# Gathering the experts' rows by a sorted table of tokens instead of scattering them into slots

### What is the reference?

```python
# B, S, C = 8, 256, 256 -> T = 2048 tokens; E = 8 experts; F = 1024; TOP_K = 2
x = x + xattn(layernorm(x), ctx, ctx, mask, ...)       # 16 heads of 64, 120 keys
z = layernorm(x).reshape(-1, 256)
probs = softmax(z @ Wg)                                # (2048, 8)
vals, idx = top_k(probs, 2)
weights = vals / (sum(vals) + 1e-9)
cw = zeros((T, E)).at[arange(T)[:, None], idx].set(weights)
y = einsum('tef,efh->teh', silu(einsum('th,ehf->tef', z, W1) + b1), W2) + b2
out = einsum('te,teh->th', cw, y)
out = out + 0.1 * (silu(z @ Ws1 + bs1) @ Ws2 + bs2)
x = x + out
```

### What was edited?

The rows of all tokens are stored to DRAM in their own order (`rows_d`, and one row of padding behind them). From each chosen pair's `place` (block and lane) one-hot matrices are made, and 32 matmuls give a table `sorted_i` of the token that stands at each lane of each block, with the padding row where nobody does. GpSimd gathers the blocks by that table, 15 ahead and the others in the expert stage. The fill, the 32 scatters and the block loads are gone. `prefix` comes earlier, VectorE's first `shared_sum` later. The narrow slots come one wide slot earlier, so that a wide slot is last; the transposition of the second rows comes after the first unit of the first slot; the last store of the shared result is ScalarE's, and the final wait SyncE's.

```diff
-        if w >= 3 and w % 2:
-            SEQ.append((False, (w - 3) // 2))
+        if w >= 2 and w % 2 == 0:
+            SEQ.append((False, w // 2 - 1))
...
+        lanes = sb("lanes", [P, CHOSEN, P], BF16, so)              # CHOSEN = 32
+        at_block = sb("at_block", [P, CHOSEN, NBLK], F32, so)      # NBLK = 39
+        who = sb("who", [P, CHOSEN, 2 * NBLK], BF16, so)
...
+        SORT_AT = 2 * NF + 4
...
-                sp.dma_start(slots.rearrange("(b p) n -> p b n", p=P), padrow[:, :].rearrange("p (a n) -> p a n", a=1)
-                             .broadcast_to([P, NBLK, ROW])).then_inc(s["padded"], 16)
+                sp.dma_start(rows_d[B * S:, :], padrow[0:1, :]).then_inc(s["padded"], 16)
...
+                sp.wait_ge(s["ln2"], TILES)
+                sp.wait_ge(s["gates"], 1)
+                sp.dma_start(rows_d[0:B * S, :].rearrange("(t p) n -> p t n", p=P), xrows[:, :, :]).then_inc(s["rows_out"], 16)
                 store(0)
...
-                sp.wait_ge(s["scat"], 2 * TILES * 16)
-                for q in range(AHEAD):
-                    sp.dma_start(xs[:, q, :], slots[ROWS[q] * P:(ROWS[q] + 1) * P, :]).then_inc(xs_in[q], 16)
+                sp.wait_ge(s["hp"], G * NF)
+                load_w1(sp, 2)
...
-                sp.wait_ge(s["hp"], G * NF)
-                load_w1(sp, 2)
                 sp.wait_ge(s["yp"], G * GT)
-                store(3)
+                load_w1n(sp, 0)
...
                     if e == 1:
-                        load_w1n(sp, 0)
                         load_w2n(sp, 0)
                         load_w1n(sp, 1)
...
-                pool.wait_ge(s["placed"], 1)
-                pool.wait_ge(s["half"], 2)
+                def gather(q):
+                    nc.gpsimd.indirect_dma_start(
+                        out=xs[:, q % XU, :], out_offset=None, in_=rows_d,
+                        in_offset=bass.IndirectOffsetOnAxis(ap=sorted_i[:, ROWS[q]:ROWS[q] + 1].bitcast(U32), axis=0)).then_inc(xs_in[q % XU], 16)
+
+                pool.wait_ge(s["rows_out"], 16)
                 pool.wait_ge(s["padded"], 16)
-                for t in range(TILES):
-                    for c in range(2):
-                        nc.gpsimd.indirect_dma_start(
-                            out=slots, out_offset=bass.IndirectOffsetOnAxis(ap=place[:, c, t:t + 1].bitcast(U32), axis=0),
-                            in_=xrows[:, t, :], in_offset=None).then_inc(s["scat"], 16)
+                pool.wait_ge(s["sorted_s"], 1)
+                for q in range(XU):                                 # XU = 15
+                    gather(q)
...
+                    for q in range(XU, NBLK):                       # in the loop over slots n
+                        if SLOT_OF[q - XU] == n - 1:
+                            gather(q)
...
+                for i, (op, n) in enumerate(((ALU.arith_shift_right, 7), (ALU.bitwise_and, P - 1))):
+                    link(nc.vector.tensor_scalar(split_i[:, i, :], place[:, :], n, None, op))
+                link(nc.vector.tensor_copy(split_f[:, :, :], split_i[:, :, :]))
+                numbers = lambda n: blockno[:, 0:n].rearrange("p (a e) -> p a e", a=1).broadcast_to([P, CHOSEN, n])
+                link(nc.vector.tensor_tensor(at_block[:, :, :], over(split_f[:, 0, :], NBLK), numbers(NBLK), ALU.is_equal))
+                for c in range(2):
+                    q = slice(c * TILES, (c + 1) * TILES)
+                    for i in range(2):
+                        nc.vector.tensor_tensor(who[:, q, i * NBLK:(i + 1) * NBLK], at_block[:, q, :], over(tokens[:, i, :], NBLK), ALU.mult).then_inc(s["who_s"], 1)
+                nc.vector.tensor_tensor(lanes[:, :, :], over(split_f[:, 1, :], P), numbers(P), ALU.is_equal).then_inc(s["who_s"], 1)
+
+                def sort_out():
+                    dve.wait_ge(s["table_p"], 1)
+                    v = bank_m[:, 2 * TE:2 * TE + 2 * NBLK].rearrange("p (j b) -> p j b", j=2)
+                    link(nc.vector.tensor_scalar(table[:, :], v[:, 0, :], float(P), float(NOBODY), ALU.mult, ALU.add))
+                    link(nc.vector.tensor_tensor(table[:, :], table[:, :], v[:, 1, :], ALU.add))
+                    nc.vector.tensor_copy(sorted_i[:, :], table[:, :]).then_inc(s["sorted_s"], 1)
...
                         if n >= POOL_LO:
                             hidden_lo(n)
+                        if n == SORT_AT:
+                            sort_out()
...
                         if i == 0:
-                            dve.wait_ge(s["outst"], 16 * G)
+                            dve.wait_ge(s["outst"], 16 * (G - 1))
+                        if i == UNIT0[1]:
+                            dve.wait_ge(s["outst_last"], 16)
...
                 rows_t(0)                                           # ScalarE
+                act.wait_ge(s["ysum"], G * GT)
+                act.dma_start(out_v[:, (G - 1) * GT:, :], xall[:, (G - 1) * GT:, :]).then_inc(s["outst_last"], 16)
                 silu(0)                                             # its second unit now has rows_t(1) ahead of it
                 next_loads(0)
-                rows_t(1)
...
+                        if g == 0 and f == NF - 2:                  # TensorE, down(0)
+                            prefix()
...
+                def sort():
+                    pe.wait_ge(s["who_s"], 5)
+                    for i in range(CHOSEN):
+                        last = nc.tensor.matmul(bank_m[:, 2 * TE:2 * TE + 2 * NBLK], lanes[:, i, :], who[:, i, :], start=i == 0, stop=i == CHOSEN - 1)
+                    last.then_inc(s["table_p"], 1)
...
                 for n in range(G * NF):
                     if n:
                         up(n)
+                    if n == SORT_AT:
+                        sort()
...
-                    if n == NF + 1:
-                        prefix()
...
                         last.then_inc(s["g1"], 1)                   # expert_up
+                        if n == 0 and u == 0:
+                            rows_t(1)
...
                 expert_up(0)
-                rows_t(1)
```

More of the change, by code:

```diff
@@ L46, in xattn_moe_kernel @@
     NOBODY = B * S
+    CHOSEN = 2 * TILES
     ROW = C + 9
@@ L117, in xattn_moe_kernel @@
         ebi = sb("ebi", [P, 2, NS], I32)
+        sorted_i = sb("sorted_i", [P, NBLK], I32)
         lg = sb("lg", [P, TILES, NE], F32)
@@ L136, in xattn_moe_kernel @@
         onesb = sb("onesb", [P, P], BF16)
-        iotas = sb("iotas", [P, NE + TILES + NBLK], I32)
+        iotas = sb("iotas", [P, NE + TILES + P], I32)
         ones8 = sb("ones8", [P, NE], F32)
@@ L142, in xattn_moe_kernel @@
         STEPS = NF // W2_PART
-        AHEAD = 8
         NPIECES = NE * NF * C // CW
@@ L148, in xattn_moe_kernel @@
         w2s = nc.dram_tensor("w2s", (2 * NE * P, NF * C), F32, kind="Internal").ap()
-        slots = nc.dram_tensor("slots", (NBLK * P, ROW), F32, kind="Internal").ap()
+        rows_d = nc.dram_tensor("rows_d", (B * S + 1, ROW), F32, kind="Internal").ap()
         z = ExitStack()
@@ L181, in xattn_moe_kernel @@
         am = ExitStack()
+        so = ExitStack()
+        lanes = sb("lanes", [P, CHOSEN, P], BF16, so)
+        at_block = sb("at_block", [P, CHOSEN, NBLK], F32, so)
+        who = sb("who", [P, CHOSEN, 2 * NBLK], BF16, so)
+        so.close()
         xs = sb("xs", [P, XU, ROW], F32, am)
@@ L191, in xattn_moe_kernel @@
         falling = sb("falling", [P, NE], F32, ro)
-        blockno = sb("blockno", [P, NBLK], F32, ro)
+        blockno = sb("blockno", [P, P], F32, ro)
         cnti = sb("cnti", [P, NE], I32, ro)
@@ L199, in xattn_moe_kernel @@
         ebf = sb("ebf", [P, NS], F32, ro)
-        place = sb("place", [P, 2, TILES], I32, ro)
+        place = sb("place", [P, CHOSEN], I32, ro)
+        split_i = sb("split_i", [P, 2, CHOSEN], I32, ro)
+        split_f = sb("split_f", [P, 2, CHOSEN], F32, ro)
+        tokens_i = sb("tokens_i", [P, 2, TILES], I32, ro)
+        tokens = sb("tokens", [P, 2, TILES], F32, ro)
+        table = sb("table", [P, NBLK], F32, ro)
         ro.close()
@@ L219, in xattn_moe_kernel @@
                    sc mx ex rc nrm tp pt pv a_hi a_lo wo_d x2 ln2 dv_st dv_ag dv_rs dv_ms dv_nb
-                   ztp z_hi z_lo lg2 l2_s lgt lgc xb2 ws1_in ws2_in ws1_hi ws1_lo ws2_hi ws2_lo hp silu h_hi h_lo_pool h_lo_dve yp half ysum outst
-                   rexp rdve rpre scat placed ebready b2in we_in0 we_in1 we_ready xsT_p xsT_h xsT_l w1_hi w1_lo w2n_in g1 b1_c hsilu hh_hi_s hh_lo_s g2w p_in0 p_in1 p_hi p_lo p_hi_out p_lo_out g2 yadd yw_s added nopped""".split()
+                   ztp z_hi z_lo lg2 l2_s lgt lgc xb2 ws1_in ws2_in ws1_hi ws1_lo ws2_hi ws2_lo hp silu h_hi h_lo_pool h_lo_dve yp half ysum outst outst_last
+                   rexp rdve rpre gates rows_out who_s table_p sorted_s placed ebready b2in we_in0 we_in1 we_ready xsT_p xsT_h xsT_l w1_hi w1_lo w2n_in g1 b1_c hsilu hh_hi_s hh_lo_s g2w p_in0 p_in1 p_hi p_lo p_hi_out p_lo_out g2 yadd yw_s added nopped""".split()
         s = {n: sem(n) for n in names}
```

(54 more changed lines are left out.)

### What does the profiler show before the change?

How to read it: one execution, slowest core, us unless ns; L and a number is a source line. 1 busy time by engine, 2 the same in 40 slices (tenths; PEclk the granted TensorE clock), 3 DMA queues, 4 the chain that set the end, 5 groups by cost and what they waited for, 6 DMA issues and landing times.

```text
span 663.1 us, 13266 instructions
## 1 busy us (share of the span) xinstructions
PE 613.1 (92%) x4679; PEld 542.5 (82%) x4679; DVE 351.2 (53%) x724; ACT 373.0 (56%) x1036; POOL 306.8 (46%) x340
## 2 busy tenths in 40 slices
PE   7999999999999999999984599899999999999992
PEld 6777787678767966789862488899999999999992
DVE  4676446743775266657933041755555464646440
ACT  4778428752785187473343063665848475667540
POOL 4975618862887187462577400042331414233223
PEclk9999999999999999999996599799999999999997
DMA  8892433445335524000074137998898989897141
GB/s 269 246 243 65 117 125 128 144 144 162 113 120 182 169 100 132 1 0 33 1 260 160 66 98 229 297 355 241 245 313 221 333 250 309 269 283 264 23 139 16
DMA packets 65804, 113.81 MB, mean 172 GB/s; under 512 B 8684, under 2 KB 39180, under 8 KB 63820
## 3 DMA queue, kind: packets, MB, share of 16 engines
q1 hardware_dynamic: 46716, 68.17, 33.6%
q10 hardware_dynamic: 11776, 35.99, 14.6%
q0 software_dynamic: 7248, 8.81, 6.7%
HBM read 80.24 MB, written 33.62 MB: 172 GB/s over the span
## 4 chain that ended last, share of the span: by engine, by line
PE 70%; ACT 9%; issue 7%; DVE 6%; POOL 5%; DMA 1%; ACTq 0%; DVEq 0%; POOLq 0%
ACT pr L1043 7%; PE bank_s L291 4%; PE bank_t L292 4%; PE bank_t L291 4%; PE bank_t L293 4%; PE bank_s L293 4%; PE bank_s L292 4%; PE bank_s L1529 4%; PE bank_q L291 4%; PE bank_q L292 4%; PE bank_q L293 4%; PE bank_m L291 3%; PE bank_m L292 3%; PE bank_m L293 3%; PE bank_k L292 3%
## 5 line engine op out<-in xcount | busy, mean ns | idle before, releaser
L1043 ACT ACTIVATE pr<-bank_s,nmax 128x120 f32<-128x120 f32 x256 | 88.5, 372 | 42.8 <-DVE nmax L651 42.4
L579 POOL TENSOR_TENSOR nop<-nop 128x1 f32<-128x1 f32 x39 | 16.3, 418 | 202.2 <-DVE yw L971 199.8
L955 DVE TENSOR_TENSOR hh_lo<-hbT,hh_hi 128x512 fp32r<-128x512 f32 x78 | 53.7, 692 | 71.7 <-ACT hh_hi L1168 56.6
L475 POOL TENSOR_TENSOR pr<-pr,rsum 128x480 f32<-128x480 f32 x64 | 62.8, 989 | 62.3 <-DVE rsum L655 61.9
L1165 ACT ACTIVATE hbT<-bank_s,b_col 128x256 f32<-128x256 f32 (+1 forms) x120 | 42.7, 421 | 74.4 <-issue 31.5
L580 POOL DMA_INDIRECT out_dram<-yw,xs x39 | 61.9, 1587 | 8.0 <-POOL nop L579 7.3
L1131 ACT ACTIVATE xg<-bank_s,bias_t 128x512 f32<-128x512 f32 x32 | 22.0, 689 | 60.3 <-PE bank_s L293 50.3
L1043 ACT ACTIVATION_READ_ACCUMULATOR pr<-bank_s,nmax 128x1 f32 x256 | 55.6, 217 | 0.0
L1168 ACT ACTIVATE hh_hi<-hbT 128x512 fp32r<-128x512 f32 x78 | 49.3, 632 | 2.5
L1022 ACT ACTIVATE qh<-bank_q,bias_t 128x512 f32<-128x512 f32 x32 | 22.6, 706 | 42.4 <-PE bank_q L293 42.4
L651 DVE TENSOR_REDUCE nmax<-bank_s 128x4 f32<-128x480 f32 x64 | 38.9, 650 | 7.3 <-PE bank_s L1300 6.6
(11 more groups left out here) (353 smaller groups left out, 2163.1 us busy)
## 6 DMA issues: line engine op xcount, KB each, us to landing
praw<-in_L_ffn_W SPq DMA_DIRECT2D x32, 256.0 KB, 2.8
w2s<-zg_hi SPq DMA_DIRECT2D x32, 256.0 KB, 3.6
w2s<-zg_lo SPq DMA_DIRECT2D x32, 256.0 KB, 3.8
aT_hi<-w2s SPq DMA_DIRECT2D x32, 256.0 KB
aT_lo<-w2s SPq DMA_DIRECT2D x32, 256.0 KB
w2n_hi<-w2s ACTq DMA_DIRECT2D x6, 1024.0 KB
w2n_lo<-w2s ACTq DMA_DIRECT2D x6, 1024.0 KB
slots<-padrow SPq DMA_DIRECT2D x1, 5167.5 KB, 24.4
```

The costliest lines, as they stand in the source:

```text
L475: nc.gpsimd.tensor_tensor(pt, pt, rsum[:, n % 2, h, :].rearrange("p (t a) -> p t a", a=1).broadcast_to([P, GT, SK]), ALU.mult).then_inc(s[ ...
L955: nc.vector.tensor_tensor(hh_lo[:, n % 2, u, :], hbT[:, i % 4, :], hh_hi[:, n % 2, u, :].bitcast(F32), ALU.subtract).then_inc(s["hh_lo_s"], 1)
L1043: last = nc.scalar.activation(pr[:, n % 2, h, t, :], bank_s[h][:, t * SK:(t + 1) * SK], ACT.Exp, bias=nmax[st], accum_out=ssum[st])
```

### How long did it take before?

| what | before |
|---|---|
| median of 3 runs (lowest to highest) | 663.87 us (662.81 to 664.03) |
| profiled execution, its own time | 664.87 us |
| its span | 663.1 us |
| PE busy | 613.1 us, 92% |
| ACT, DVE, POOL busy | 373.0, 351.2, 306.8 us |
| granted TensorE clock over the span | 0.967 |
| granted clock, 355 to 380 us | 0.50 |
| granted clock, 415 to 420 us; 420 to 425 us | 0.50; 0.82 |
| `slots<-padrow`, the fill | 5167.5 KB, issued at 23.7 us, 24.4 us to landing |

### Faster or slower?

New time over old: 0.9639, so faster.

| | before | after |
|---|---|---|
| median of 8 runs (lowest to highest) | 662.59 us (661.59 to 664.03) | 638.80 us (637.91 to 639.76) |
| ratio, 95% interval | | 0.9639 (0.9625 to 0.9653) |
| profiled execution, its own time; span | 664.87; 663.1 us | 638.95; 637.0 us |
| granted clock over the span | 0.967 | 0.989 |

The two profiled spans differ by 26.1 us, the medians by 23.8 us; the profiled execution of before lay 2.3 us above its median.

The account below looks back on a forecast made before the run. The prediction took TensorE to set the time almost everywhere, except where the change acts. Its terms summed as 663.9 - 29 + 6 + 4 + 1 - 6 - 1.4 = 638.5 us, range 629 to 652 us.

Parts of the forecast that it names:

- run of scatters gone: Third down projection and late ups before it: dropping GpSimd's 32 scatters, which starve other engines, saves about 29 us.
- run of 15 gathers added: GpSimd's burst of 15 gathers, about 19 us long, should cost little since starvation set in some 20 us late: 6 us.
- VectorE's new work on the path: Comparisons and products ahead of the third group's hidden_lo operations: up to 11 us, 4 us of it on the path.
- 32 small matmuls of the sort: Sorting on TensorE was put at 1 to 2 us, entered in the sum as 1 us.
- beginning of the expert stage: Copying the second rows before the second unit avoids TensorE's 3.27 us wait and the half clock after it: about 6 us saved.
- last block: At the end a wide slot comes last, so its last scatter need not wait for its neighbour's landing: about 1.4 us less.
- The fill of `slots` with padding rows costs nothing: The fill overlaps attention and was claimed to cost nothing visible, so it has no term in the sum.
- ran short of instructions: While GpSimd issues the 32 scatters, 330.6 to 373 us, the other engines lack instructions; the scatter costs about 29 us.

Follow-up runs that it names:

- run 5: Not a label of a run: the words stand in "after TensorE had run 5 matmuls in 5 us", where "run" is a verb, about the kernel before.

### Why was the prediction right, and which of its terms were mis-sized?

**The main cause.** The kernel before issued 32 indirect transfers from GpSimd without a break, one per 1.27 us for 42 us, while the shared expert ran. From about 10 us into that run instructions of the other engines came late, and from 350 us on, 20 us into it, TensorE ran about one matmul per microsecond. Its third down projection took 37.4 us instead of 11.5 us. With the very same 32 scatters, but a wait for their landing after every eighth, that projection took 11.7 us and the kernel 648.3 us instead of 662.4 us. With half of the scatters (the second choices' left out) it took 639.7 us instead of 664.3 us. The change replaces the run of 32 by one of 15, and that shortening is what brings most of its gain, 28.9 - 8.7 = 20.2 of 26.1 us in the profiled executions. The table isn't the only way to it: the breaks gave 14 us and the new order at the expert stage alone 8.7 us, so both together without the table would come to about 640 us, an estimate that adds the two gains; no run joined them.

The prediction had named this cause and put its cost at 29 us. The traces give 28.9 us: the stretch from ScalarE's first SiLU of the third group to its copy of the first rows for the experts took 70.25 us before, and 41.3 us undisturbed (42.6 us measured in the changed kernel with its first 15 gathers in three runs of 5, less 1.3 us for the sort's matmuls). Of that, 25.9 us lie in the third down projection (37.4 less 11.5 us) and some 3 us in the products before it.

**The rest of the sum, term by term** (spans, 26.1 us apart):

| term | predicted, us | measured, us |
|---|---|---|
| run of scatters gone | -29 | -28.9 |
| run of 15 gathers added | +6 | +8.7 |
| VectorE's new work on the path | +4 | about 0 |
| 32 small matmuls of the sort | +1 | +1.3 |
| beginning of the expert stage | -6 | -4.8 |
| last block | -1.4 | -2.3 |

The first four rows are a split of one difference, the stretch's 70.25 us before less 51.33 us after, so they add up by construction; the split rests on the undisturbed length above. All six come to -26.0 us, and the first SiLU of the third group stood 0.1 us earlier. The forecast was 638.5 us with a range of 629 to 652 us; 638.8 us were measured. The closeness is partly luck: the terms were off by +2.7, -4.0, +0.3, +1.2 and -0.9 us and nearly cancelled, and the sum started from 663.9 us, 1.3 us above the median of all eight runs.

- *A short run of gathers should cost little, 6 us.* The kind was right and the size too small: it cost 8.7 us. The forecast let starvation set in some 20 us late; with the scatters the first products came late after 10 us, and here TensorE ran at full rate for 16 us beside the gathers, then no matmul ran for 6.4 us, waiting for a SiLU that ScalarE started 7 us after its input was there, and the clock came back from half some 4 us later. With the 15 gathers in three runs of 5 the stop was gone and the kernel took 631.6 us; the stretch named above was 8.7 us shorter. Reading rows does the harm as writing them does: with the 15 gathers issued twice the kernel took 646.0 us.
- *VectorE's new comparisons and products put 4 us on the path.* This step was wrong. The operations were real, 8.8 us (1.46, 2.96 and 4.42 us), but they ended at 335.9 us, when only two of the third group's SiLUs had been made. ScalarE then waited 0.18 us for VectorE. I had counted their length and guessed the slack, where the slack could have been read: the subtraction of one product is needed only two products later, and the routing chain had begun earlier.
- *Taking the second rows' copy earlier saves 6 us.* Before, TensorE waited 3.27 us and then ran at half clock for a few microseconds. After, there is no such wait, and from the first rows to the last block's sum the traces have 242.1 us instead of 246.8 us, so 4.8 us. With the order alone changed and all scatters kept, the kernel took 655.6 us instead of 664.3 us. The half clock wasn't sure to follow the wait: with half of the scatters TensorE waited the same 3.27 us, the granted clock stayed at 1.00, and the part behind the first rows was 4.0 us shorter than before.
- *A wide slot last saves 1.4 us.* From the last block's sum to the end of the span it is 9.9 us instead of 12.2 us. Of the 2.3 us, 1.6 us lie before the last indirect add starts (1.49 us after that sum begins, instead of 3.05 us), as forecast; the other 0.7 us lie behind it, where the final wait moved from GpSimd to SyncE. That the move is their cause is only inferred.
- *The fill of `slots` with padding rows costs nothing.* Right: it put the DMA share over 1 from 25 to 40 us, and without it that fell to 0.43 and less, but the SiLUs of the third group began at 333.81 and 333.70 us.

**What the engines lacked stays open.** The prediction said that they ran short of instructions. The traces fit that: within the slow third down projection TensorE needs nothing of another engine for most of its matmuls, and the profile names no releaser ("issue"), or "remote" for ScalarE. But they don't show it. Plain bandwidth it was not: the DMA share was 0.33 while TensorE, VectorE and ScalarE stood. The Trainium skill, in "DMA: Bandwidth & Descriptors", section "Queues, rings and completion order", has each DMA engine take turns between its queue rows packet by packet, with the instruction refill on row 14, a row kept for the runtime. The profile lists instruction transfers on two queues, 25 packets on q14 and 39 on q8. By the page's rule a refill should not wait long behind GpSimd's transfers; no run here shows a refill's own delay, and the trace of before has no instruction transfer at all between 353 and 386 us. A late refill that ended the slow stretch would have to stand near 376 us, where TensorE recovered, and none does.

In the kernel before, the granted clock fell to 0.50, the lower level of 1.2 GHz, after TensorE had run 5 matmuls in 5 us, and was back at 1.00 once dense work had returned. The Trainium skill, in "TensorE: Matmul & The Clock Gate", Part 1, says that the clock gate halves the array's clock when it has been idle and restores it when it is busy; this trace agrees. With half of the scatters, where the run ended sooner, the clock stayed at 1.00.

### What carries over to other kernels?

Look at what every engine does during a long run of indirect transfers, also of engines that don't wait for any of them: when several engines slow down at once with no releaser named, try breaking the run up before redesigning the data flow. Here one wait for landing after every eighth scatter brought 14 us, and three runs of 5 gathers instead of one of 15 brought 7 us more on top of the change. A new VectorE block on a stage's eve should be priced by the consumer's slack, read from the order of waits, and not by its length.

### What did the runs show of the hardware that I had not expected?

- 32 indirect transfers of 128 rows of 1,060 bytes, issued 1.27 us apart without a break, slow TensorE and ScalarE, and with them VectorE, which waits for ScalarE; it begins 10 to 16 us into the run and ends 1 to 3 us after the end of its last issue. In the kernel before, TensorE ran about one matmul per microsecond with no releaser named; in the changed kernel ScalarE came 7 us late, and TensorE stood for 6.4 us waiting for it.
- A break is enough in which GpSimd issues nothing for 2.6 us (the 15 gathers issued twice) or for 1.8 to 4.2 us (a wait for landing after every eighth scatter): the next run again has 8 us or more before anything is felt, at first in delays of 0.5 to 1.5 us. So the cost grows faster than the length: 6.6 us for a run of 16 scatters, 28.9 us for one of 32, and 15.4 us for two runs of 15 gathers with a break between them.
- Reading rows from DRAM does this (8.7 us for a run of 15) as writing rows to DRAM does (6.6 us for a run of 16).
